# Layer 0 of a graph network: scatter addresses behind inverse counts, broadcast loads further ahead of stores, clearings ahead of the loads

## The diff under test

- `load_bc` and `store_sums` are ordered by `lagged_by_two` in place of `lagged`: each broadcast load stands one group further ahead of the stores, in both convs.
- The store of `first_d` and its wait move behind the first loop of conv 0.
- VectorE's clearing of three PSUM banks and of small tiles stands ahead of the wait for the loads; two of the four transposed columns and one small product go to other PSUM places, as the cleared banks are no longer free.
- In the second loop of conv 0 the wait for `landed` and the writing of `to` stand behind the inverse counts.

```diff
+def lagged_by_two(eng, count, first, second):
+    first(0, 0)
+    first(1, 1)
+    with eng.Fori(2, count - 1, 2) as i:
+        first(i, 0)
+        second(i - 2, 0)
+        first(i + 1, 1)
+        second(i - 1, 1)
+    second(count - 2, 0)
+    second(count - 1, 1)
...
+            columns = [bank[3][:, 0:NT], bank[3][:, 256:256 + NT], bank[6][:, 0:NT], bank[6][:, 256:256 + NT]]
...
-                    sp.wait_ge(firsts_ready, 1)
-                    sp.dma_start(first_d.rearrange("(a r p) -> r a p", a=2, p=P), firsts[:, :, :]).then_inc(rows_out, 16)
...
-                    sp.wait_ge(rows_out, 48)
+                    sp.wait_ge(rows_out, 32)
...
-                        lagged(sp, n, load_bc, store_sums)
+                        lagged_by_two(sp, n, load_bc, store_sums)
                         if conv == 0:
+                            sp.wait_ge(firsts_ready, 1)
+                            sp.dma_start(first_d.rearrange("(a r p) -> r a p", a=2, p=P), firsts[:, :, :]).then_inc(rows_out, 16)
...
+                    for k in range(3):
+                        nc.vector.memset(bank[k][:, :], 0.0)
+                    for part in split.values():
+                        nc.vector.memset(part[:, NT:NTP], -1.0)
+                    nc.vector.memset(edgesT[:, :, :], 0.0)
+                    nc.vector.memset(counts[:, :], 0.0)
+                    link(nc.vector.memset(edge_cols[:, :, :], 0.0))
                     dve.wait_ge(loads, 16 * len(plan))
...
-                    link(nc.vector.memset(edge_cols[:, :, :], 0.0))
...
-                    for k in range(3):
-                        link(nc.vector.memset(bank[k][:, :], 0.0))
                     link(nc.vector.memset(dstF[:, 0:1], -1.0))
-                    link(nc.vector.memset(edgesT[:, :, :], 0.0))
-                    link(nc.vector.memset(counts[:, :], 0.0))
                     link(nc.vector.tensor_copy(iota[:, :], K0[:, Z_IOTA:Z_IOTA + NLO]))
-                    for part in split.values():
-                        link(nc.vector.memset(part[:, NT:NTP], -1.0))
...
-                                dve.wait_ge(e["landed"], g + 1)
-                                nc.vector.tensor_copy(to_all[:, bass.ds(g * G, G)], later[:, 2, :])
-                                nc.vector.tensor_copy(to[:, s, :], later[:, 2, :]).then_inc(e["to_ready"], 1)
-                                dve.wait_ge(e["to_ready"], g + 1)
                             else:
                                 last.then_inc(e["combine_ready"], 1)
                             dve.wait_ge(e["he_ps"], g + 3)
...
                             nc.vector.reciprocal(binv[:, s, :], binv[:, s, :]).then_inc(e["binv_ready"], 1)
+                            if conv == 0:
+                                dve.wait_ge(e["landed"], g + 1)
+                                nc.vector.tensor_copy(to_all[:, bass.ds(g * G, G)], later[:, 2, :])
+                                nc.vector.tensor_copy(to[:, s, :], later[:, 2, :]).then_inc(e["to_ready"], 1)
+                                dve.wait_ge(e["to_ready"], g + 1)
```

More of the change, by code:

```diff
@@ L422, in _ @@
                     sp.wait_ge(meta_out, 16)
+                    sp.wait_ge(rows_out, 48)
                 @block.gpsimd
@@ L478, in _ @@
                         for b in range(2):
-                            last = nc.tensor.transpose(bank[k][:, b * (NT // 2):(b + 1) * (NT // 2)], rowsF[:, k, b, :],
+                            last = nc.tensor.transpose(columns[k][:, b * (NT // 2):(b + 1) * (NT // 2)], rowsF[:, k, b, :],
                                                        K[0:NT // 2, K_ID:K_ID + NT // 2])
@@ L484, in _ @@
                     nc.tensor.matmul(bank[5][:, D:D + 1], wqT[:, :], C["bqk"][:, :], start=True, stop=True)
-                    nc.tensor.matmul(bank[6][0:1, 0:D], C["bqk"][:, :], wqT[:, :], start=True, stop=True)
-                    nc.tensor.matmul(bank[6][0:1, D:D + 1], C["bqk"][:, :], C["bqk"][:, :], start=True, stop=True)
+                    nc.tensor.matmul(bank[5][0:1, 256:256 + D], C["bqk"][:, :], wqT[:, :], start=True, stop=True)
+                    nc.tensor.matmul(bank[5][0:1, 256 + D:256 + D + 1], C["bqk"][:, :], C["bqk"][:, :], start=True, stop=True)
                     nc.tensor.matmul(bank[7][:, 0:D], wvT[:, :], wo[:, :], start=True, stop=True)
@@ L583, in _ @@
                     for j in range(2):
-                        nc.scalar.activation(urow[:, j * TW:j * TW + D + 1], bank[6][0:1, 0:D + 1], ACT.Copy)
+                        nc.scalar.activation(urow[:, j * TW:j * TW + D + 1], bank[5][0:1, 256:256 + D + 1], ACT.Copy)
                     nc.scalar.activation(W["Wvo"][:, :], bank[7][:, 0:D], ACT.Copy).then_inc(act_link, 1)
@@ L671, in _ @@
                     for k, dst in enumerate((srcF[:, :], dstF[:, 1:NT + 1], nextF[:, :], ew[:, :])):
-                        link(nc.vector.tensor_copy(dst, bank[k][:, 0:NT]))
+                        link(nc.vector.tensor_copy(dst, columns[k]))
                     link(nc.vector.tensor_scalar(low[:, :], dstF[:, 1:NT + 1], float(HEDGES), None, ALU.is_lt))
                     link(nc.vector.tensor_reduce(cnt[:, :], low[:, :], AX_X, ALU.add))
-                    link(nc.vector.memset(edge_cols[:, :, :], 0.0))
                     link(nc.vector.tensor_scalar(edge_cols[:, 0, 0:NGE], dstF[:, 1:NT + 1:G], first_row, None, ALU.mult))
```

## The computation

```
def _hconv(x, W, b, src, dst):          # N_HEDGES = 10000
    x = x @ W
    deg_n, deg_e = counts of src, counts of dst
    Dinv, Binv = 1/deg_n, 1/deg_e       # 0 where the count is 0
    he  = Binv[:, None] * segment_sum(x[src], dst, N_HEDGES)
    out = Dinv[:, None] * segment_sum(he[dst], src, N_NODES)
    return out + b
h = relu(layernorm(x));  h = relu(_hconv(h, W1, b1));  x = x + _hconv(h, W2, b2)
```

## Baseline

| | |
|---|---|
| median of 3 executions | 3203.34 us (3199.05 to 3210.53) |
| profiled execution | 3211.34 us, span 3209.6 us |
| granted TensorE clock, mean | 0.827 |
| busy | PE 67%, VectorE 66%, ScalarE 52%, GpSimd 50% |

### Its profile

The page is one execution under the profiler, slowest core; times in us unless marked ns, Lnnn a source line. Parts: engine busy times, 40 slices in busy tenths (PEclk is TensorE's granted clock), DMA queues, the critical chain, the costliest instruction groups (busy, mean ns, idle before and its releaser), DMA issues. The chain is left out here.

```text
span 3209.6 us, 49066 instructions
## 1 busy us (share of the span) xinstructions
PE 2148.1 (67%) x10561; PEld 1509.4 (47%) x10561; DVE 2130.9 (66%) x8721; ACT 1684.0 (52%) x4589; POOL 1606.2 (50%) x1491
## 2 busy tenths in 40 slices
PE   3673535637776877777745877788767777773666
PEld 1232422525544656666632333344336666662555
DVE  5688423318885988888857777777726444441999
ACT  2493101218883655556547988888945444440222
POOL 3200467340007888888827665565517777774000
PEclk9797767769995777766767999999988887876999
DMA  2397422439997877777737999999956555542998
GB/s 68 96 366 315 88 37 70 119 44 323 325 323 259 260 231 239 241 234 247 228 93 219 291 287 279 292 288 287 276 169 200 181 183 185 184 151 90 309 323 283
DMA packets 494679, 696.61 MB, mean 217 GB/s; under 512 B 66363, under 2 KB 357398, under 8 KB 485932
## 3 DMA queue, kind: packets, MB, share of 16 engines
q1 hardware_dynamic: 416414, 511.30, 50.2%
q0 software_dynamic: 63360, 130.75, 15.3%
q10 hardware_dynamic: 14736, 52.96, 4.4%
HBM read 394.91 MB, written 327.18 MB: 225 GB/s over the span
## 5 line engine op out<-in xcount | busy, mean ns | idle before, releaser
L262 POOL DMA_INDIRECT xs<-x_d,table_src x400 | 384.3, 961 | 363.1 <-DVE x L1486 131.6
L262 POOL DMA_INDIRECT xs<-n_d,srcI x200 | 244.5, 1223 | 324.2 <-DVEq L1135 268.7
L262 POOL DMA_INDIRECT xd<-n_d,dstI x200 | 235.3, 1176 | 60.9 <-issue 54.5
L262 POOL DMA_INDIRECT xd<-x_d,table_dst x200 | 210.8, 1054 | 65.1 <-issue 65.1
L1700 POOL DMA_INDIRECT r_d<-rd,out_row x200 | 196.3, 982 | 61.8 <-issue 59.2
L1823 PE MATMUL bank<-xs,same 128*128 128x129 f32 x400 | 107.6, 358 | 125.3 <-DVE same L1765 67.1
L459 POOL DMA_INDIRECT sum_d<-add,to x40 | 64.3, 1609 | 251.0 <-ACT add L648 237.7
L1641 PEld LDWEIGHTS bank<-nmsg,same 128*128 128x128 f32 x400 | 62.1, 195 | 266.7 <-ACT sums L1573 208.9
L1641 PE MATMUL bank<-nmsg,same 128*128 128x128 f32 x400 | 100.5, 334 | 128.6 <-ACT sums L1573 77.6
L238 DVE RECIPROCAL rs<-root 128x4 f32<-128x4 f32 (+3 forms) x253 | 52.3, 207 | 188.3 <-ACT root L257 157.0
L257 ACT ACTIVATE root<-tmp,eps 128x4 f32<-128x4 f32 (+3 forms) x253 | 76.8, 304 | 190.5 <-DVE tmp L233 190.4
(11 more groups left out here) (382 smaller groups left out, 7196.3 us busy)
## 6 DMA issues: line engine op xcount, KB each, us to landing
n_d<-T SPq DMA_DIRECT2D x98, 528.0 KB, 3.8
nt<-n_d SPq DMA_DIRECT2D x49, 1056.0 KB, 7.0
r<-r_d SPq DMA_DIRECT2D x98, 520.0 KB, 5.6
bc<-dst_d SPq DMA_DIRECT2D x170, 256.0 KB, 4.7
r_d<-nv SPq DMA_DIRECT2D x49, 528.0 KB, 7.9
v_d<-nv SPq DMA_DIRECT2D x49, 528.0 KB, 7.8
nv<-v_d SPq DMA_DIRECT2D x49, 528.0 KB, 4.1
x_d<-x SPq DMA_DIRECT2D x100, 256.0 KB, 3.9
```

The lines of the kernel that those rows point to most:

```text
L262: pool.indirect_dma_start(out=out, out_offset=None, in_=table, in_offset=bass.IndirectOffsetOnAxis(ap=index, axis=0)).then_inc(s, 16)
```

## Forecast, written ahead of the run

The prediction took cross-engine waits between groups in layer 0, the first 450 us, as the limit; 3.3 (set-up) + 11 (masks) + 12 (scatter loop) = 26 us less gave 3177 us, 0.8% faster, range 3163 to 3191 us.

## Timing with the edit

New time over old: 0.9902, so faster.

| | before | after |
|---|---|---|
| median | 3204.33 us (10 executions) | 3171.66 us (9 executions) |
| ratio, 95% interval | | 0.9902 (0.9887 to 0.9917) |
| span of the profiled execution | 3209.6 us | 3173.5 us |
| granted TensorE clock, mean | 0.827 | 0.836 |

The change makes the kernel 32.7 us faster (27 to 36 us by the interval). Two more executions of the changed kernel on record, 3175.23 us (the profiled one) and 3186.33 us, are not among the nine; with them its median would be 3175.23 us. The forecast was 26 us faster, 3177 us, within 3163 to 3191 us. Of its three terms two came out within 1 us, and the third, the scatter loop, was worth half as much again. All readings of traces here come from one profiled execution of each kernel.

A forecast was written before the change was run, and what follows sets the result against it.

The forecast's parts named there:

- three terms: Layer 0's predicted savings: set-up 3.3 us, mask stretch of conv 0 11 us, scatter loop of conv 0 12 us.
- the scatter loop: Conv 0's scatter loop: period of 12.76 us falls to GpSimd's own pace, 11.26 us; 8 x 1.5 = 12 us gained.
- The set-up: Before the loads: of 3.70 us from first clearing to first shift, some 3.3 us go into idle time.
- The mask loop: Conv 0's mask stretch: VectorE's 15.4 us of waits for bc go, part becomes waits for er; 11 us gained.
- the discount for the next wait in line: Conv 0's mask stretch: part of the 15.4 us wait for bc turns into a wait for er, leaving 11 us.
- the forecast's chain: Conv 0's scatter loop: the 12.76 us period holds landing, address, inverse count, he, product and addition in a chain.
- Conv 1: Conv 1's gathers follow each other without waits for bc, so the lag gives nothing there.
- The way to slower that was named: Scatter loop: lower PE clock doubles product times, say 15 us for each of ten groups, 3225 us; slower had chance 0.02.

## Looking back

### Why the prediction was right in direction and range, and where its sum was too small

**The main cause.** The kernel got 32.7 us faster, and in the traces layer 0 ended 33.15 us earlier. Layer 0 is one convolution done twice (conv 0 and conv 1) over ten groups of edges: a mask loop gathers rows and sums them, and a scatter loop forms the rows `he` of the hyperedges and lets GpSimd scatter each group's sums by four issues. 18.59 us of the gain come from the scatter loop of conv 0, 11.77 us from its mask loop, 3.33 us from the set-up. In the scatter loop the kernel before let VectorE wait for the landing of the scatter of two groups earlier (the moment at which the engines learn that its rows are written) before it made the next inverse count. The rows `he` wait for that count, and ScalarE makes the addition of the group before behind them, for which GpSimd's next scatter waits. So that scatter began 3.4 us after the landing (landing at about 386.5 us, next scatter at 389.93). With the wait behind the count, alone, the loop's nine intervals went from 12.59 to 10.60 us; with the wait taken off VectorE altogether and its order left as it was, to 11.08 us, an address copy on GpSimd included. So it is the wait, and GpSimd's own pace is what remains.

**The set-up, forecast at 3.3 us, measured at 3.33.** The clearings went into time in which VectorE had waited for the loads anyway, and GpSimd's first index copy moved from 39.49 to 36.16 us. VectorE's first work on the loaded rows began 0.32 us later in the execution after (22.98 us against 22.66), so the set-up itself became 3.65 us shorter. Here the row-by-row sum of a serial chain was enough.

**The mask loop, forecast at 11 us, measured at 11.77: close, and in part by luck.** The step was: 15.4 us of waits for the broadcasts go, and part of them turns into waits for gathered rows. The wait for the broadcasts fell to nothing and that for gathered rows rose from 4.8 to 11.6 us, which leaves 8.6 us. Up to the start of the last group's sum on TensorE the loop gained 9.0 us. The other 3.0 us are that sum itself, before and after (timeline of TensorE):

```profile
145.49 6.66 PE L525 MATMUL bank<-mask,h 128*128 128x512 f32 x8 [3.62 <-ACT h L615]
```

```profile
133.17 3.70 PE L540 MATMUL bank<-mask,h 128*128 128x512 f32 x8 [1.44 <-ACT h L630]
```

The same eight products took 6.66 us at a granted clock of 0.55 before and 3.70 us at 1.00 after. From their end to the store of the degree table, which closes the stretch, it took 149.2 us before and 149.3 after. The forecast had no term for this. Not all of it is the order's doing: in two runs with the old order of loads the same eight products took 5.40 us at 0.68. With the order of loads and stores changed alone the degree table's store came 11.0 us earlier. The removed wait by itself would have promised 15.4 us, so the discount for the next wait in line was needed, but it measures 6.8 us and not the 4.4 that were taken off.

**The scatter loop, forecast at 12 us, measured at 18.59: the step that failed in size.** The mechanism was right in the main: the wait leaves the path and GpSimd sets the period. One link of the forecast's chain was not on it: the product of the next addition had ended at about 382.2 us, 4 us ahead of the landing. What failed is the pace. It was taken from one interval, the last of the loop before, 11.26 us, and the gain was counted for the eight intervals ahead of it at 1.5 us each. These eight gained 17.29 us, and the ninth 1.30. GpSimd's pace is 10.53 us on average and 9.96 at the least. It is made of four issues (7.10 us from the first's start to the last's end), the landing of the last (1.86 to 1.91 us after that end where no load runs beside it, by VectorE's write that it releases), and 0.92 to 1.18 us until the next issue. A further 2.2 us of the 18.59 are issues that became shorter, which no term held.

The 11.26 us held a long landing. Two broadcast loads of conv 1 were issued beside the last scatter of that group (timeline of before):

```profile
433.68 1.55 POOL L459 DMA_INDIRECT sum_d<-add,to  x1 [0.30 <-issue]
433.72 0.81 SPq L387 DMA_DIRECT2D bc<-dst_d  x2
```

GpSimd then stood idle for 4.16 us where it later stood 2.85. That loads in that place prolong a landing was shown in the changed kernel: held back from there, they cut it from 2.72 to 1.94 us on average, and GpSimd's idle time from 3.80 to 3.10. For that one interval two runs agree, though neither was made for it. With the addresses' place changed alone these loads were issued 5.0 us ahead of the end of the group's last issue, and GpSimd stood 2.76 us; with the order of loads changed alone 1.2 us ahead of it, and GpSimd stood 4.49 us. In the kernel before it was 1.5 us.

Two statements of the Trainium skill bear on this. The landing where no load runs beside it shows in the changed kernel also as the 2.28 us between the last scatter and conv 1's first index copy. The Trainium skill's "DMA: Bandwidth & Descriptors", section "Anatomy of one DMA — SWDGE (gpsimd) path", puts a fixed cost of about 2.0 us on such a DMA, most of it the confirmation that the last byte has been written; the trace agrees in size, and no run here shows what the time is made of. The longer landings come when loads of SyncE run at the same time. The same page of the Trainium skill, section "Queues, rings and completion order", says that each DMA engine serves the queues that have work in turn, packet by packet; that fits the 0.78 us by which holding the loads back shortened the landing, though no run here shows the turns themselves.

**Conv 1, forecast to gain nothing, gave 0.85 us back.** From the last scatter of conv 0 to the end of layer 0 it took 265.99 us before and 266.84 after; over all six traces it took 264.76 to 268.30 us, so the 0.85 us are within what executions differ by. The wait for the broadcasts was not on its path: its gathers follow each other, at about 11.0 us a group in both kernels.

**The way to slower that was named, a lower clock that makes the products of the scatter loop the limit, didn't occur:** the granted clock over the scatter loop went from 0.74 to 0.81 (over the whole span from 0.827 to 0.836), and the additions were ready before the landing (349.65 us against about 352.1).

### What to carry to other kernels

Where one engine works through a list of waits, put the wait that ends last behind everything that others wait for from that engine; a wait for a slot to come free belongs next to the write into the slot. Value a removed wait by the wait that comes next behind it, look which engine's work ends the stretch (here a sum on TensorE, worth 3.0 us), and take that one's pace from several repetitions, not from the last one of a loop, which runs beside the start of the next stage.

### What was not expected of the hardware

The landing of an indirect scatter isn't a constant: the idle time between two groups' scatters was 2.8 to 4.3 us in one loop of the changed kernel, with the long ones (3.5 to 4.3 us) where SyncE's loads of 256 KB were issued beside the group's last scatters.

The start of conv 1's scatters goes roughly with TensorE's granted clock. From the last gather's end to the first scatter passed 32.84 us before and 35.80 us after. Two windows that end about where the first scatter starts, 15 us of before and 17 us of after (busy us of PE, PEld, DVE, ACT, POOL with instructions, granted clock, DMA share, GB/s):

```profile
577.00:592.00 15.00, 11.79 (x75) 11.63 (x76) 7.37 (x24) 3.43 (x12) 0.17 (x1) 0.73 0.55 172
```

```profile
544.00:561.00 17.00, 13.44 (x77) 13.17 (x78) 7.60 (x25) 3.60 (x13) 0.46 (x1) 0.61 0.50 154
```

Over the last 15 us ahead of the first scatter the granted clock is 0.73 before and 0.61 after. A clock of 0.73 against 0.61 is a longer share of the stretch at 2.4 GHz and not at 1.2; ahead of the windows TensorE had worked 5.8 us in 15 us before and 7.2 us in 16 us after. In the four other traces the gap was 32.56, 33.00, 34.38 and 34.50 us, at 0.76, 0.73, 0.72 and 0.64 over its last 15 us. The 33.00 us are those of the new order of loads alone, so that order by itself doesn't lengthen it. That the clock makes the gap, and not only goes with it, was not tried, and why the clock rose later after the change stays open.
